# A graph kernel on one core: routing two graphs at a time ahead of its use, and aggregation alternating with products

**Trace summary.** The page is one execution under the profiler, slowest core; times in us unless marked ns, Lnnn a source line. Parts: engine busy times, 40 slices in busy tenths (PEclk is TensorE's granted clock), DMA queues, the critical chain, the costliest instruction groups (busy, mean ns, idle before and its releaser), DMA issues. The chain is left out here.

```text
span 1517.6 us, 39024 instructions
## 1 busy us (share of the span) xinstructions
PE 1427.6 (94%) x11474; PEld 1273.3 (84%) x11475; DVE 1136.7 (75%) x2641; ACT 1005.8 (66%) x3145; POOL 445.7 (29%) x529
## 2 busy tenths in 40 slices
PE   7899999999999999999999999999769999998885
PEld 6898999898989999899999999999657777777774
DVE  4777888777878787888887887877667676665685
ACT  4666777777777777777777777777644455444595
POOL 0222323223233232222322323322223444443100
PEclk9899999999999999999999999999889999999998
DMA  5966555666655566665566665566434332220898
GB/s 178 260 136 143 151 128 130 151 155 160 154 145 128 135 156 161 152 155 135 128 152 160 158 161 137 128 139 144 120 98 144 135 104 70 81 71 1 296 406 325
DMA packets 142135, 230.37 MB, mean 152 GB/s; under 512 B 17666, under 2 KB 34050, under 8 KB 142082
## 3 DMA queue, kind: packets, MB, share of 16 engines
q1 hardware_dynamic: 133634, 212.95, 53.7%
q10 hardware_dynamic: 8448, 16.78, 2.9%
HBM read 89.15 MB, written 39.85 MB: 85 GB/s over the span
## 5 line engine op out<-in xcount | busy, mean ns | idle before, releaser
L269 POOL TENSOR_TENSOR prob<-prob,norm 128x512 f32<-128x512 f32 x256 | 266.8, 1042 | 745.5 <-DVE norm L373 745.5
L302 ACT ACTIVATE prob<-logits,neg_max 128x128 f32<-128x128 f32 x1024 | 398.4, 394 | 85.5 <-DVE neg_max L362 85.5
L43 PE MATMUL bank<-hT_hi,w_hi 128*128 128x256 f32 x1024 | 303.6, 296 | 9.5 <-ACT v L326 6.7
L43 PE MATMUL bank<-hT_hi,w_lo 128*128 128x256 f32 x1024 | 293.0, 286 | 0.0
L43 PE MATMUL bank<-hT_lo,w_hi 128*128 128x256 f32 x1024 | 292.5, 286 | 0.0
L357 DVE SCALAR_TENSOR_TENSOR logits<-scores_ps,adj 128x512 f32<-128x512 f32 x256 | 176.7, 690 | 109.0 <-PE scores_ps L421 105.9
L309 ACT ACTIVATE probT<-probT_ps 128x512 f32<-128x512 f32 x256 | 153.0, 598 | 104.9 <-PE probT_ps L428 100.5
L43 PEld LDWEIGHTS bank<-hT_hi,w_hi 128*128 128x128 f32 x1024 | 199.3, 195 | 17.9 <-ACT v L326 8.9
L43 PEld LDWEIGHTS bank<-hT_lo,w_hi 128*128 128x128 f32 x1024 | 199.3, 195 | 0.0
L43 PEld LDWEIGHTS bank<-hT_hi,w_lo 128*128 128x128 f32 x1024 | 198.8, 194 | 0.0
L302 ACT ACTIVATION_READ_ACCUMULATOR prob<-logits,neg_max 128x1 f32 x1024 | 195.2, 191 | 0.0
(11 more groups left out here) (138 smaller groups left out, 2862.0 us busy)
## 6 DMA issues: line engine op xcount, KB each, us to landing
stack<-qk SPq DMA_DIRECT2D x768, 128.0 KB, 2.5
x_in<-in_x SPq DMA_DIRECT2D x32, 512.0 KB, 4.5
x_res<-in_x SPq DMA_DIRECT2D x64, 256.0 KB, 3.0
x_dram<-x_res SPq DMA_DIRECT2D x64, 256.0 KB, 2.6
x_in<-x_dram SPq DMA_DIRECT2D x32, 512.0 KB, 3.7
y<-outs ACTq DMA_DIRECT2D x16, 1024.0 KB, 11.8
w_hi<-x_dram SPq DMA_DIRECT2D x8, 1024.0 KB, 18.1
out_dram<-outs SPq DMA_DIRECT2D x24, 256.0 KB, 2.0
```

The lines of the kernel that those rows point to most:

```text
L43: last = nc.tensor.matmul(out, a, b, start=(n == 0), stop=(n == len(terms) - 1))
L269: nc.gpsimd.tensor_tensor(prob[:, slot], prob[:, slot], norm[:, slot].unsqueeze(2).to_broadcast([N, R, N]), ALU.mult).then_inc(normed, 1)
L302: last = nc.scalar.activation(prob[:, slot, r], logits[:, slot, r], ACT.Exp, bias=neg_max[:, slot, r:r + 1], accum_out=row_sum[:, slot, r: ...
```

**Starting point.**

- median of 3 runs: 1516.68 us (1510.53 to 1519.92)
- profiled execution: 1519.4 us, span 1517.6 us
- PE busy, share of the span: 1427.6 us, 94%
- DVE busy: 1136.7 us, 75%
- ACT busy: 1005.8 us, 66%
- POOL busy: 445.7 us, 29%
- granted TensorE clock, mean: 0.979

**Task.**

```python
h = jnp.maximum(_layernorm(x, axis=-1), 0.0)
x = x + _L1_gnn_ref(h, adj, L1_gnn_router_w, L1_gnn_router_b, L1_gnn_expert_w, L1_gnn_bn_gamma, L1_gnn_bn_beta)
...
scores = x.mean(axis=1) @ router_w + router_b
top1 = jnp.argmax(scores, axis=-1)
W = expert_w[top1]
support = jnp.einsum('bnh,bhk->bnk', x, W)
out = jnp.einsum('bnm,bmk->bnk', adj, support)
s = jax.ops.segment_sum(out.sum(axis=1), top1, num_segments=n_exp)
ss = jax.ops.segment_sum((out * out).sum(axis=1), top1, num_segments=n_exp)
cnt = jax.ops.segment_sum(jnp.ones_like(top1, dtype=out.dtype), top1, num_segments=n_exp) * out.shape[1]
...
y = (out - m) * inv * bn_gamma[top1][:, None, :] + bn_beta[top1][:, None, :]
return jax.nn.relu(y)
```

**Change tried.** The router works on two graphs at a time, each in a partition of its own, and twice for a group: M0 for graphs 0 and 1, M1 for graphs 2 and 3. On PE one M is 4 matmuls with two columns of means in place of 16 with one. On DVE one M is five instructions in place of six: a `scalar_tensor_tensor` compares and multiplies in one step. `top1` lies in two partitions, and waits on `routed` count twice a group. The orders are new on every engine: on PE one aggregation stands behind each product, M0 is made between P2 and Z2 for the P0 of the next iteration, M1 between P0 and Z0 for the P2 of the same iteration. The counts of the graphs of an expert are summed over the two partitions by the product with ones, and scaled and inverted behind it.

```diff
@@ -577,18 +576,21 @@
-    PE_ORDER = "Z0 Z1 J P0 P1 Z2 P2 Z3 P3 M"
-    ACT_ORDER = "A2' A3' Z0 P0 A0 A1 Z1 P1 Z2 P2 Z3 P3"
-    DVE_ORDER = "M' Y0 Y1 S3' N0 Z0 S0 Z1 S1 Y2 N1 Z2 S2 Y3 J Z3"
-    POOL_ORDER = "N0 P0 N1 P1 P2 P3"
-    SP_ORDER = "X1 P0 X0 P1 J P2 P3"
-    AHEAD = {"sp": {"X0": 2, "X1": 1, "J": 2, "P": -1}, "pe": {"J": 1, "P": -1}, "act": {"A": 1, "P": -1},
-             "dve": {"N": 1, "J": 1, "S": -1}, "pool": {"N": 1, "P": -1}}
-
-
-    START = {("act", -1): "A0 A1 U2", ("act", 0): "A2' A3' Z0 Z1 Z2 Z3 A0 A1 U3",
-             ("dve", -1): "N0 N1 J U2", ("dve", 0): "Y0 Y1 Z0 Z1 N0 Y2 Y3 Z2 J Z3",
-             ("dve", 1): "M' N1' Y0 Y1 U3 N0 Z0 S0 Z1 S1 Y2 N1 Z2 S2 Y3 J Z3"}
+    PE_ORDER = "P0 M1 Z0 P1 Z1 P2 M0 Z2 P3 J Z3"
+    ACT_ORDER = "P0 A2 Z0 P1 A3 Z1 P2 A0 Z2 P3 A1 Z3"
+    DVE_ORDER = "M1 Y0 Z0 S0 Y1 N0 Z1 S1 M0 Y2 Z2 S2 Y3 J Z3 S3 N1"
+    POOL_ORDER = "P0 P1 N0 P2 P3 N1"
+    SP_ORDER = "P0 P1 X1 P2 P3 X0 J"
+    AHEAD = {"sp": {"X0": 2, "X1": 1, "J": 2, "P": -1}, "pe": {"J": 1, "P": -1, "M1": -1},
+             "act": {"A0": 1, "A1": 1, "P": -1}, "dve": {"N": 1, "J": 1, "S": -1, "M1": -1}, "pool": {"N": 1, "P": -1}}
+
+
+    START = {("act", -1): "A0 A1 U2", ("act", 0): "A2 Z0 A3 Z1 U3 A0 Z2 A1 Z3",
+             ("dve", -1): "N0 N1 J U2", ("dve", 0): "Y0 Z0 Y1 N0 Z1 M0 Y2 Z2 U3 Y3 J Z3 N1"}
...
@@ -830,40 +830,38 @@
-                        wait(dve, router_scored, group + 1)
-                        nc.vector.tensor_tensor(score[:], router_ps[0:1, 0:G * E].rearrange("p (g e) -> p g e", g=G),
-                                                rb[:].unsqueeze(1).to_broadcast([1, G, E]), ALU.add).then_inc(router_step, 1)
...
+                        wait(dve, router_scored, r + 1)
+                        nc.vector.tensor_tensor(score[:], router_ps[0:2, 0:E], rb[:], ALU.add).then_inc(router_step, 1)
+                        wait(dve, router_step, 3 * r + 1)
                         nc.vector.tensor_reduce(score_max[:], score[:], X, ALU.max).then_inc(router_step, 1)
...
+                        wait(dve, router_step, 3 * r + 2)
+                        nc.vector.scalar_tensor_tensor(out=candidate[:], in0=score[:], scalar=score_max[:], in1=expert_less_e[:],
+                                                       op0=ALU.is_ge, op1=ALU.mult).then_inc(router_step, 1)
+                        wait(dve, router_step, 3 * r + 3)
                         nc.vector.tensor_reduce(first[:], candidate[:], X, ALU.min).then_inc(first_ready, 1)
-                        wait(dve, first_ready, group + 1)
-                        nc.vector.tensor_scalar(top1[:, bass.ds(G * group, G)], first[:], float(E), float(E - 1), ALU.add,
+                        wait(dve, first_ready, r + 1)
+                        nc.vector.tensor_scalar(top1[:, bass.ds(r, 1)], first[:], float(E), float(E - 1), ALU.add,
                                                 ALU.min).then_inc(routed, 1)
...
-            then_wait(nc.vector.tensor_copy(inv_count[:], router_ps[:, 0:E]))
+            then_wait(nc.vector.tensor_scalar(all_count[:], router_ps[:, 0:E], float(N), 1.0, ALU.mult, ALU.max))
+            then_wait(nc.vector.reciprocal(inv_count[:], all_count[:]))
...
@@ -925,19 +923,18 @@
-                        wait(pe, mean_ready, G * (group + 1))
-                        wait(pe, routed, group)
-                        for k in range(G):
-                            for c in range(KC):
-                                last = nc.tensor.matmul(router_ps[0:1, E * k:E * k + E], mean_h[:, k, c:c + 1], rw[:, c],
-                                                        start=(c == 0), stop=(c == KC - 1))
+                        wait(pe, mean_ready, G * group + 2 * g + 2)
+                        wait(pe, routed, 2 * group + g)
+                        for c in range(KC):
+                            last = nc.tensor.matmul(router_ps[0:2, 0:E], mean_h[:, c, 2 * g:2 * g + 2], rw[:, c],
+                                                    start=(c == 0), stop=(c == KC - 1))
                         last.then_inc(router_scored, 1)
                     elif token == "P":
...
-                        if g == 0:
-                            wait(pe, routed, group + 1)
-                        e = pe.value_load(top1[0:1, bass.ds(n, 1)], min_val=0, max_val=E - 1)
+                        if g % 2 == 0:
+                            wait(pe, routed, 2 * group + g // 2 + 1)
+                        e = pe.value_load(expert_of(group, g), min_val=0, max_val=E - 1)
```

More of the change, by code:

```diff
@@ L510, in expert_layer @@
     z_lo = sb("z_lo", [128, G, KC, N], F32R)
-    mean_h = sb("mean_h", [128, G, KC])
+    mean_h = sb("mean_h", [128, KC, G])
     sums = sb("sums", [N, 2, E, D])
     rw = sb("rw", [128, KC, E])
[L514 to L521, removed]
+    rb = sb("rb", [2, E])
+    expert_less_e = sb("expert_less_e", [2, E])
+    score = sb("score", [2, E])
+    score_max = sb("score_max", [2, 1])
+    candidate = sb("candidate", [2, E])
+    first = sb("first", [2, 1])
+    top1 = sb("top1", [2, B // 2], I32)
     bn = sb("bn2", [N, G, 6])
@@ L714, in body @@
                         n = G * group + g
[L715 to L717 removed]
+                        if g % 2 == 0:
+                            wait(pool, routed, 2 * group + g // 2 + 1)
+                        e = pool.value_load(expert_of(group, g), min_val=0, max_val=E - 1)
                         wait(pool, out_copied, n + 1)
@@ L832, in body @@
                         wait(dve, z_made, n + 1)
-                        wait(dve, router_scored, group)
+                        wait(dve, router_scored, 2 * (group - 1) + g // 2 + 1)
                         if g == 0:
-                            wait(dve, routed, group)
-                        nc.vector.tensor_copy(mean_h[:, g].rearrange("p (a b) -> p a b", a=2), z[:, :, :, N]).then_inc(mean_ready, 1)
+                            wait(dve, routed, 2 * group)
+                        nc.vector.tensor_copy(mean_h[:, :, g].rearrange("p (a b) -> p a b", a=2), z[:, :, :, N]).then_inc(mean_ready, 1)
                     elif token == "Z":
@@ L849, in body @@
-                        wait(dve, router_step, 4 * group + 1)
-                        nc.vector.tensor_reduce(score_max[:], score[:], X, ALU.max).then_inc(router_step, 1)
-                        wait(dve, router_step, 4 * group + 2)
-                        nc.vector.tensor_tensor(best[:], score[:], score_max[:].unsqueeze(2).to_broadcast([1, G, E]),
-                                                ALU.is_ge).then_inc(router_step, 1)
-                        wait(dve, router_step, 4 * group + 3)
@@ L855, in body @@
-                        nc.vector.tensor_tensor(candidate[:], best[:], expert_less_e[:].unsqueeze(1).to_broadcast([1, G, E]),
-                                                ALU.mult).then_inc(router_step, 1)
-                        wait(dve, router_step, 4 * group + 4)
+                            dve.wait_ge(const_loaded, 80)
+                        wait(dve, router_scored, r + 1)
+                        nc.vector.tensor_tensor(score[:], router_ps[0:2, 0:E], rb[:], ALU.add).then_inc(router_step, 1)
@@ L957, in _ @@
             pe.wait_ge(count_ready, 1)
-            nc.tensor.matmul(router_ps[:, 0:E], ones[0:1, :], inv_count1[:], start=True, stop=True).then_inc(inv_count_made, 1)
+            nc.tensor.matmul(router_ps[:, 0:E], ones[0:2, :], count[:], start=True, stop=True).then_inc(inv_count_made, 1)
             for n in range(2 * E):
```

34 lines of the change are left out of this document (17 added, 17 removed).

**Predicted.** DVE's chain, with holds by POOL's sums, was to bound the kernel at 17.8 us a group in loops. Products ending 12.0 us earlier gave 1519.4 - 12.0 = 1507.4, taken as 1505 us for the median; range 1486 to 1522.

**Effect.** The kernel now needs 1.1% less time.

The changed kernel takes 1500.18 us (median of 4 runs, 1498.45 to 1502.72), the kernel before 1514.72 (1510.53 to 1519.92): a ratio of 0.989, 95% interval 0.987 to 0.992 (the ratio is estimated from all executions of both; the quotient of the two medians is 0.990). The profiled execution took 1500.94 us, with a span of 1499.1. Predicted were 1505 us and a range of 1486 to 1522.

What follows compares the result with a forecast made beforehand.

Steps and rivals of the forecast that it cites:

- its own sum: Whole profiled execution: 1519.4 us before, less 12.0 us, gives 1507.4 us.
- What bounds the kernel: Expert layer's steady part: DVE takes the bound from PE, whose wait moves from P0 (1.1 us) to P2 (about 1.6).
- the walk: DVE's steps through one group, timed from var_eps of the last N1: period 17.8 us in loops, about 17.3 unrolled.
- The main case: Steady groups with top and S2 both held by POOL's sums: 1505 us, own range 1498 to 1511, chance 0.45.
- rival 1: One hold by a POOL sum missing in DVE's period: 0.95 us less in 14 periods, 1492 us, chance 0.23.
- S2's hold: S2 on DVE, due at 11.98 during POOL's sum of 11.57 to 12.84, waits it out: 0.90 us.
- S0's race: S0 on DVE starts at v+3.75, 0.12 us ahead of POOL's sum of graph 1 (v+3.87), so is not held.
- Rival 3: S0 waits for POOL's sum of graph 1: +1.25 us in each period, 17.5 us, total 1522, chance 0.17.
- PE alone needs 16.1 us: PE's own time per group: products, aggregations, two routings, J and loop's end, without waiting for DVE, 16.1 us.
- The beginning: First group: DVE reaches the last expert's low part earlier, so P0 starts at 1124.0 instead of 1127.58.
- The end: Group 15: no clock fall, about 0.6 us wait at P2; products end at 1399.0 instead of 1411.0.

**Why the prediction was right, point by point.**

Against its own sum (1507.4 us for the profiled execution) the measured 1500.9 is 6.5 less:

| step | predicted | measured | difference |
|---|---|---|---|
| P0 of group 0 starts | 1124.0 | 1123.1 | -0.9 |
| from there to `score` of M1 of group 0 | 5.8 | 5.2 | -0.6 |
| 14 periods, M1 to M1 | 247.2 | 239.9 | -7.3 |
| `score` of M1 to P2 of group 14 | 2.2 | 1.8 | -0.4 |
| P2 of group 14 to the last product's end | 19.8 | 21.5 | +1.7 |
| behind the last product | 106.6 | 107.5 | +0.9 |

- **What bounds the kernel: right.** The hole at P0 is gone, the steady one is before P2 behind `top` of M1, 0.68 us where 1.6 stood in the walk. One copy more on DVE did not lengthen the period, since a register load ran under it, but less load time on DVE shortened it (17.05 to 16.47), and 0.44 us more on PE did not lengthen it.
- **The walk of DVE: right up to one step.** From var_eps at 1299.91: z_lo0 was forecast at 2.70 and came at 2.76, S0 3.75 and 3.77, M0's first row 8.14 and 8.20. Then `top`, forecast at 9.02 and held to 9.97, came at 9.09 and was over at 9.23. This is the mis-sized term: 0.95 us of hold, measured none. It accounts for 0.75 of the period (17.8 forecast, 17.05 measured), and with two elements a partition it comes back, with nearly the forecast stage. (The walk's last step adds 2.01 for N1 where its own row has 2.08; that is 0.07 of the period.)
- **The main case's number, partly by luck.** What happened is rival 1 (one hold is missing, that of the one-element `top`), with 1492 us and a chance of 0.23; the walk as it stands, with 0.45, was wrong in this step. The time still fell into the walk's own range of 1498 to 1511, for three reasons: the missing hold gives 0.75 us a period and not 0.95; in four iterations of unrolled code M0's `candidate` is held instead (1.24 to 1.28 us for 0.21), which no rival had; and the end and what lies behind it took 2.6 us more than in the sum.
- By the Trainium skill (VectorE: DVE Perf Modes, What auto-detection actually checks) the two-port mode asks for outermost non-unit dimensions that are even or equal in and out. The prediction took one element a partition for equal, which would have kept the hold; the section has no word on a form without any such dimension. The trace does not agree with that reading (0.14 us inside a sum of 1.30), and the measurement decides. The Trainium skill's rule on two SBUF inputs (SBUF — State Buffer, Who interferes with whom) holds: S2 1.63 us, `candidate` 1.24 to 1.28 in the four places, all in unrolled code, where it meets a sum.
- **S2's hold: right**, 1.63 us (1.38 in the walk's row). **S0's race: right in the loops**, where POOL waits (1.62). It is lost at 1149.18 (1.76) and 1371.56 (1.71), in unrolled code. Rival 3 was near: the kernel with N1 early lost it in each period.
- **PE alone needs 16.1 us: right**, 16.12 and 16.13 in two kernels without a hole.
- **The beginning: right** within 0.9 us, 0.7 of it in the attention layer's end.
- **The end: the mechanism right, the size 1.7 us off.** No fall of the clock, but P2 of group 15 waited 1.08 for `top` of M1, not 0.6: the four S ahead of it are all held (1.63 to 1.83 us), and M1 stands behind them. That is 0.5 of the 1.7; another 0.3 is a wait of M0's products on PE for a copy of means behind the held S0 (1373.40). No row of a wait stands for the rest. Timeline of PE:

```profile
1385.70 0.49 PE L43 MATMUL out_ps<-w_hi,z_hi 128*128 x1 [1.08 <-DVE top L857]
```

- What the prediction took for granted and no number betrayed: the gaps between Z and S as fixed costs of S. They are loads behind a waiting instruction; read early, all but S1's, they bring the largest gain that was found here (stage 268.5 to 255.2 us).

**What to carry to other kernels.**

Where two engines shut each other out, ask for each small instruction on the critical queue whether it starts inside the other's long one, and which form it has; a tenth or two of a microsecond can decide that in each period, so an edit's worth can't be added to another's. Put a register load ahead of the instruction that waits for a semaphore, not behind it, and not ahead of one that doesn't wait. And before removing a stall, follow the work that is put elsewhere to who waits for it there.

**What the runs showed that was not expected.**

- Forms under a running sum of POOL: `tensor_scalar` on one element a partition 0.14 us, `tensor_reduce` of four elements 0.14 (`first` at 1310.96 in the kernel with S1's load late, inside the sum from 1310.82 to 1312.13); `tensor_scalar` on two elements 0.87 to 1.10, on four 1.01; `scalar_tensor_tensor` on four and `tensor_tensor` on 16, both from SBUF alone, up to 1.36 and 1.26.
- A kernel with extra work can run faster: with 0.44 us more on PE per group the stage was 2.7 us shorter in the one execution profiled, through the race at S2.
- The unchanged attention layer ended up to 9.7 us apart between profiled executions of kernels that differ only behind it; why was not followed up.
